# Cross attention: turned maxima in two parts, in the free columns of the score banks

### What is the reference?

```python
B, T, S, D, H = 32, 112, 375, 256, 16        # batches, queries, keys, width, heads
q1, q2 = q[..., :8], q[..., 8:]              # [B, H, T, 8]
k1, k2 = k[..., :8], k[..., 8:]              # [B, H, S, 8]
a1 = softmax(einsum('bhtd,bhsd->bhts', q1, k1) / sqrt(8))
a2 = softmax(einsum('bhtd,bhsd->bhts', q2, k2) / sqrt(8))
out = einsum('bhts,bhsd->bhtd', a1 - lam * a2, v) * 0.8
x = layernorm(x + out @ Wo.T + bo)
```

### What does the change do?

The turning of the maxima leaves the step bank. For each half of 16 units it becomes two matmuls against 56 columns of the identity each, in place of one transpose of 112. They write columns 448 to 503 of a score bank, which the scores (columns 0 to 447) leave free: parts 15 and 16 of the batch before for half 0, parts 3 and 4 for half 1. Each goes ahead of the scores of its part. ScalarE reads each piece after the exponential of the same part, and the scores two parts later wait for that read. The DMA of the row waits for both pieces. `STEP_AT` and `READ_AT` lose `row0` and `row1`, so `step` looks back to other users of the bank; `rank` no longer waits for `row1`.

```diff
-STEP_AT = {"score": (0, -2), "row1": (3, 0), "out1": (7, -1), "heads": (11, -1), "proj": (13, -1),
-           "row0": (15, 1), "out0": (18, 0), "turn": (22, -1)}
-READ_AT = {"score": (1, -2), "row1": (4, 0), "out1": (8, -1), "heads": (12, -1), "proj": (14, -1),
-           "row0": (16, 1), "out0": (19, 0), "turn": (23, -1)}
+STEP_AT = {"score": (0, -2), "out1": (7, -1), "heads": (11, -1), "proj": (13, -1), "out0": (18, 0), "turn": (22, -1)}
+READ_AT = {"score": (1, -2), "out1": (8, -1), "heads": (12, -1), "proj": (14, -1), "out0": (19, 0), "turn": (23, -1)}
+ROW_PARTS = {15: (0, 0, 1), 16: (0, 1, 1), 3: (1, 0, 0), 4: (1, 1, 0)}
+HALF = T // 2
...
-                    wait(sp, read[f"row{h}"], b + 1)
+                    wait(sp, row_read[h], 2 * (b + 1))
...
+                def row_out(b, e, h, half):
+                    p, cols = b % nb, slice(half * HALF, (half + 1) * HALF)
+                    wait(act, row_full[h], 2 * b + half + 1)
+                    wait(act, row_loaded[h][p], 16 * (b // nb))
+                    nc.scalar.activation(neg_mx[:, p, h, cols], bank_score[e % 2][0:16, 4 * T:4 * T + HALF], ACT.Copy,
+                                         scale=-1.0).then_inc(row_read[h], 1)
...
-                    if name in ("row0", "row1"):
-                        h = int(name[-1])
-                        wait(act, row_loaded[h][p], 16 * (b // nb))
-                        nc.scalar.activation(neg_mx[:, p, h], bank[0:16, 0:T], ACT.Copy, scale=-1.0).then_inc(read[name], 1)
-                    elif name == "heads":
+                    if name == "heads":
...
+                        if e in ROW_PARTS:
+                            h, half, lag = ROW_PARTS[e]
+                            if on(c + lag):
+                                row_out(c + lag, e, h, half)
...
+                def row(b, e, h, half):
+                    rows_of = slice(half * HALF, (half + 1) * HALF)
+                    wait(pe, max_read, 2 * GROUPS * b + GROUPS * (h + 1))
+                    wait(pe, probs_ready, PARTS * (b - (1 - h)) + e - 1)
+                    nc.tensor.matmul(bank_score[e % 2][0:16, 4 * T:4 * T + HALF], mx[:, b % nb, 16 * h:16 * h + 16],
+                                     ident[0:T, rows_of], start=True, stop=True).then_inc(row_full[h], 1)
+
                 def scores(b, e):
...
                     wait(pe, probs_ready, PARTS * b + e - 1)
+                    if e - 2 in ROW_PARTS:
+                        h, half, lag = ROW_PARTS[e - 2]
+                        if on(b + lag):
+                            wait(pe, row_read[h], 2 * (b + lag) + half + 1)
...
-                    wait(pe, read["row1"], min(hi + 3, B))
                     wait(pe, read["score"], min(hi + 1, B))
...
                         g, k = divmod(e, CHUNKS)
+                        if e in ROW_PARTS:
+                            h, half, lag = ROW_PARTS[e]
+                            if on(c + lag):
+                                row(c + lag, e, h, half)
                         if on(c):
                             scores(c, e)
```

More of the change, by code:

```diff
@@ L795, in cross @@
         read = {n: ph.sem(f"read_{n}") for n in names}
+        row_full, row_read = ph.sems("row_full", 2), ph.sems("row_read", 2)
         recip_ready, weight_ready, heads_ready, stats_ready, mv_ready, x_bias_ready, small_ready, y_ready = (
@@ L995, in _ @@
                                                  bias=small[:, p, 3:4]).then_inc(y_ready, 1)
-                        for name in ("row1", "heads", "row0", "turn", "score"):
+                        for name in ("heads", "turn", "score"):
                             at, lag = READ_AT[name]
```

### What does the profiler show before the change?

How to read it: one execution, slowest core, us unless ns; L and a number is a source line. 1 busy time by engine, 2 the same in 40 slices (tenths; PEclk the granted TensorE clock), 3 DMA queues, 4 the chain that set the end, 5 groups by cost and what they waited for, 6 DMA issues and landing times. The chain is left out here.

```text
span 1772.8 us, 46466 instructions
## 1 busy us (share of the span) xinstructions
PE 1562.0 (88%) x17664; PEld 1190.9 (67%) x17664; DVE 1128.9 (64%) x2617; ACT 900.8 (51%) x2175; POOL 756.5 (43%) x920
## 2 busy tenths in 40 slices
PE   4899999984899999998999999847999999999991
PEld 2677777763466666665666566526888888888891
DVE  4666666662778888778877788843444454444443
ACT  2344445443366666666666666533444444444443
POOL 6333444322755555776577557630121121212212
PEclk9999999997699999999999999977999999999996
DMA  6667676644344555554465455347777776767744
GB/s 177 195 185 196 188 196 190 190 116 95 121 135 136 138 144 141 157 152 136 137 165 150 123 146 158 109 139 267 251 239 253 248 247 244 263 232 253 279 131 175
DMA packets 205510, 318.93 MB, mean 180 GB/s; under 512 B 61001, under 2 KB 174057, under 8 KB 205289
## 3 DMA queue, kind: packets, MB, share of 16 engines
q1 hardware_dynamic: 183784, 249.78, 46.4%
q0 software_dynamic: 21504, 66.19, 12.4%
HBM read 224.52 MB, written 91.03 MB: 178 GB/s over the span
## 5 line engine op out<-in xcount | busy, mean ns | idle before, releaser
L1154 DVE TENSOR_REDUCE cross_mx<-cross_bank_max 112x2 f32<-112x750 f32 x512 | 460.4, 931 | 122.0 <-PE cross_bank_max L1273 119.6
L985 ACT ACTIVATE cross_probs<-cross_bank_score 125x448 f32<-125x448 f32 x768 | 406.4, 545 | 245.7 <-PE cross_bank_score L1263 242.9
L1263 PE MATMUL cross_bank_score<-cqst,ckst 97*125 97x448 f16 x768 | 284.4, 372 | 6.0 <-ACT cross_probs L985 2.4
L1273 PE MATMUL cross_bank_max<-ckst,cqst 96*112 96x375 f16 x1024 | 259.4, 336 | 29.9 <-DVE cross_mx L1154 22.0
L1458 POOL DMA_INDIRECT acc<-experts_y,experts_dest_i x64 | 99.3, 1551 | 433.1 <-ACT experts_y L1495 362.0
L1535 DVE TENSOR_TENSOR experts_hid<-experts_bank_h,experts_gated 128x256 f32<-128x256 f32 (+1 forms) x288 | 113.4, 394 | 260.1 <-ACT experts_gated L1484 256.7
L1569 PE MATMUL experts_bank_h<-experts_x_hi,w 128*128 128x256 f16 (+1 forms) x1536 | 236.9, 265 | 1.4 <-DVE experts_x_lo L1503 1.4
L1289 PE MATMUL cross_bank_out<-cross_probs,cross_val 125*32 125x112 f32 x6144 | 202.2, 265 | 0.1
L1569 PE MATMUL experts_bank_h<-experts_x_lo,w 128*128 128x256 f16 (+1 forms) x768 | 197.6, 265 | 0.0
L1273 PEld LDWEIGHTS cross_bank_max<-ckst,cqst 96*112 96x112 f16 x1024 | 129.7, 134 | 91.7 <-DVE cross_mx L1154 37.1
L1484 ACT ACTIVATE experts_gated<-experts_bank_h 128x256 f32<-128x256 f32 (+1 forms) x288 | 103.4, 359 | 165.9 <-PE experts_bank_h L1569 162.2
(11 more groups left out here) (245 smaller groups left out, 3034.4 us busy)
## 6 DMA issues: line engine op xcount, KB each, us to landing
w<-w_halves SPq DMA_DIRECT2D x24, 3072.0 KB, 12.4
experts_w_third<-w_halves SPq DMA_DIRECT2D x12, 3072.0 KB, 12.3
cross_ew<-in_experts POOLq DMA_DIRECT2D x32, 768.0 KB, 5.4
w_halves<-cross_ew_half POOLq DMA_DIRECT2D x32, 768.0 KB
ckst<-cross_k SPq DMA_DIRECT2D x96, 187.5 KB
cross_v<-front_v SPq DMA_DIRECT2D x24, 531.2 KB
cross_val<-cross_v SPq DMA_DIRECT2D x32, 398.4 KB
front_src<-in_ctx_t SPq DMA_DIRECT2D x24, 500.0 KB, 8.8
```

What stands on the lines that cost most here:

```text
L985: nc.scalar.activation(probs[:, e % PROBS], bank_score[e % 2][0:SC, 0:4 * T], ACT.Exp, scale=CROSS_SCALE).then_inc(probs_ready, 1)
L1154: nc.vector.tensor_reduce(mx[:, b % nb, 2 * n:2 * n + 2], bank_max[n % 2][0:T, :, 0:S], AX.X, ALU.max).then_inc(max_read, 1)
L1263: nc.tensor.matmul(bank_score[e % 2][0:SC, 0:pair_w], kst[:, p, g, k * SC:(k + 1) * SC], qst[:, p, g, :], start=True, stop=True).then_inc( ...
L1273: last = nc.tensor.matmul(bank_max[n % 2][0:T, i, 0:S], qst[0:STACK, p, u // 4, (u % 4) * T:(u % 4 + 1) * T], kst[0:STACK, p, u // 4, :], ...
```

### What were the times without the change?

| | |
|---|---|
| median of 3 runs | 1772.97 us (1768.34 to 1776.27) |
| the profiled execution's own time | 1774.57 us |
| its span | 1772.8 us, mean granted TensorE clock 0.959 |
| busy share of the span | TensorE matmuls 88%, VectorE 64%, ScalarE 51%, GpSimd 43% |
| maxima, VectorE reduces (L1154) | 460.4 us, 512 of 931 ns |
| exponentials, ScalarE (L985) | 406.4 us, 768 of 545 ns |
| scores, TensorE (L1263) | 284.4 us, 768 of 372 ns |

### What was expected?

The prediction took TensorE to set the pace where the change acts. It summed 1773 - 14 (wait removed) + 4 (matmuls, weight loads) + 1 (copies) = 1764, with a little more kept 1763 us, range 1750 to 1777.

### Did it help?

New time over old: 1.0043, so close to no change.

The changed kernel took 1780.62 us, median of 27 runs (1772.90 to 1790.21), against 1772.84 us for the kernel before in runs beside it (27 runs, 1767.58 to 1780.39): a ratio of 1.0043, 95% interval 1.0030 to 1.0056. The forecast was 1763 us.

The account below looks back on a forecast made before the run.

Parts of the forecast that it names:

- TensorE sets the pace there: Where the change acts, TensorE bounds: ScalarE sat idle 170.0 us of 500 before the exponentials, nearly all waiting for scores.
- its largest wait is the turning of half 0 behind VectorE's read of the projection: Part 15: TensorE waits until VectorE has read part 13's projection from the shared bank, 25.0 us in 30 batches.
- the sum: Whole kernel: 1773 - 14 + 4 + 1 = 1764 us, and with a little more of the wait kept 1763 us.
- Part of that gain is given back as waits for the maxima: Score banks: TensorE comes forward 0.47 us, then waits for VectorE's reduce; its waits for maxima grow by about 10 us.
- Two more small matmuls and weight loads: TensorE's turning of the maxima: estimated at 0.12 us more for a batch, 4 us in all.
- ScalarE's two more copies cost 1 us: ScalarE: at most 0.24 us each, 15 us mostly in idle time; scores two parts later wait for them; 1 us.
- the strongest way to a slower kernel: Scores wait for ScalarE's copy at four places: 30 us against 14, about 1793 us; slower by over 0.5%: 0.12.
- 14 us gained: Turning of half 0: 0.45 us of TensorE's removed wait kept in each of 32 batches.

### Why was the prediction wrong?

Terms for this part: a piece is one of the four small fp32 matmuls against the identity by which the changed kernel turns the maxima of a batch, each with a stationary operand of 16 columns; half 0 and half 1 are the two groups of 16 units whose maxima are turned apart; a late batch is one that stands between two routings, and its length is the distance between two starts of the same VectorE instruction at full granted clock.

The main cause: turning the maxima by four such pieces costs TensorE 2 x 0.69 = 1.38 us for a batch, where the two whole transposes cost 2 x 0.15 = 0.30. These 1.08 us outweigh the wait of 0.85 us that the change removes. Around half 0, whose wait went, TensorE's starts came only 0.37 us closer; around half 1, which had no such wait, they moved 0.53 us apart. The late batch grew by the difference, from 21.54 to 21.70 us, and the kernel went from 1772.84 to 1780.62 us (ratio 1.0043). With the same matmuls on an operand padded by zeros to 96 columns the kernel took 1771.34 us (1.0002 of before), which is all of the loss.

A part of the loss is granted clock. The changed kernel's 29 runs with a recorded clock had a mean of 0.957, the padded kernel's 10 had 0.959, and 23 runs of the kernel before had 0.960. Among runs at 0.959 or 0.960 the changed kernel's nine have a median of 1777.5 us and eleven of those 23 one of 1771.9, so some 5 to 6 us are there at the same clock (an estimate, from runs of different rounds) and 2 to 3 come with the lower one. The three kernels that kept narrow pieces in the score banks in both halves had 0.957 to 0.958. Why more of their time went at the lower level isn't shown.

**TensorE sets the pace there, and its largest wait is the turning of half 0 behind VectorE's read of the projection, 25.0 us in all.** Right for late batches: the wait is gone from the changed kernel's trace. In the first seven batches of the kernel before, TensorE doesn't set the pace alone (see the sum).

**Part of that gain is given back as waits for the maxima, about 10 us.** Wrong in this kernel: these waits went from 22.0 to 18.5 us. The dearer pieces filled TensorE's time before it could run into VectorE. Where the pieces were made cheap, the limit does show: with the padded operand the waits for maxima were 26.2 us, and those for the turning of the attention's output (`cross_heads`) 16.6 instead of 12.2. That is 12 us more than in the changed kernel, near the 10 that the prediction named.

**Two more small matmuls and weight loads cost 0.12 us for a batch, 4 us in all.** This is the step that failed, and by a factor of nine: 1.08 us for a batch, 35 us if all of it counted. It priced a piece as half a transpose plus a little. Three things were missed. A piece is no longer a transpose but an fp32 matmul, which the trace counts as two array instructions (256 for 128 pieces; 64 for 64 transposes before). Its weight load isn't made beside the matmul ahead of it: the piece starts 0.42 us after that matmul where 0.32 is usual, and what follows its scores starts 0.24 us after them where 0.19 is usual. And it is paid four times for a batch. Replacing the transposes in the old place by such matmuls, with nothing else changed, took 0.53 us for a batch and made the kernel 1.0147 of before. Of the three, the lost overlap weighs most. Pieces made by transposes of 64 and 48 tokens, one instruction each, saved only 0.12 us for a late batch and nothing that the times show (1779.79 us), and kept the 0.42 us. Two instructions on a padded operand saved 0.34 us for a late batch. The width alone isn't it: the whole transpose also has a 16-column operand, and its load began 0.16 us before it.

**ScalarE's two more copies cost 1 us, and the strongest way to a slower kernel is that scores wait for them.** Nothing speaks against the first; the second named the wrong rival. Making each copy twice left the time at 1779.89 us. The kernel came out slower through TensorE's own work, which the list of ways didn't hold.

**The sum.** The forecast was 14 us gained and 5 lost, 1763 us with a little more kept. Even with cheap pieces less would have been gained. In the first seven batches the kernel before, the one with pieces of 64 and 48 tokens, the one with the padded operand and the one with only half 0 moved all take 21.66 to 21.70 us, whatever TensorE saves. The saving turns up as a delay elsewhere: VectorE's small two-input step beside GpSimd's addition of the bias takes 0.27, 0.27, 0.56 and 0.68 us in these kernels, in this order, where it takes 0.17 alone, and TensorE waits for what follows it. GpSimd's work there runs without waiting for another engine from VectorE's statistics through a share of the expert weights to the addition. (The changed kernel takes 21.70 us in these batches too, but as TensorE's own work: the step takes 0.17 to 0.20 us.) With only half 0 moved the kernel took 1768.35 us (ratio 0.9990, not clear of no change). With the addition held back besides, the early batches fell to 21.17 us and the kernel to 1765.52 us (0.9966).

Left open: what sets the late batches at 21.36 us, which the padded kernel, the one with half 0 alone and the one with the addition held back share although TensorE's work differs. TensorE waits 0.7 to 0.8 us in such a batch, in the changed kernel 0.4 to 0.6. And why stretches at the lower clock come where they do: six of the eight profiled runs have two or three of them between 490 and 1160 us, one has one and one has none. All lie in batches that are longer than the others in the run without any as well, and the longest made one batch 5 us longer.

The Trainium skill bears on both mechanisms. Its page "TensorEngine Tiling (Array Packing)", section "Key Properties", says: "Changing tiling mode (not just tile) drains the TensorE". It doesn't say that a narrow stationary operand changes the mode by itself. If it does for fp32 matmuls, a piece between operands of 112 and 125 columns pays on both sides; the traces fit that (0.42 us ahead of the piece with 16 columns, 0.32 with 96), but no view shows a mode, and the whole transpose of 16 columns shows 0.32 us. Its page "SBUF — State Buffer", section "Who interferes with whom", says that VectorE and GpSimd share a pair of ports under an exclusive lock, and that a VectorE instruction with two inputs in SBUF contends with a GpSimd instruction that reads SBUF. The trace agrees (0.69 us beside the addition, 0.17 alone, both ending within 0.04 us).

### What carries over to other kernels?

Price a small matmul by the starts of its neighbours, not by its columns: one fp32 matmul with a 16-column stationary operand among wide ones cost 0.34 us here, and padded with zeros 0.14. A whole transpose with the same 16 columns cost 0.15. When a transpose is cut into pieces, check that the pieces are still transposes over the full array. And before counting a removed wait as a gain, look whether the distance between two batches is the same in kernels with different work on the busiest engine, while that engine's waits differ; if so, something else sets it.

### What did the runs show of the hardware that was not expected?

- A longer weight load was cheaper in the stream: 163 ns for 96 columns, begun 0.16 us before its matmul, against 95 ns for 16 columns, begun with it.
- The fp32 matmuls of the weighing, whose stationary operand has 32 columns, show the same two amounts in the kernel before: they start 0.29 us after the scores, where maxima start after 0.19, and the scores behind them are followed after 0.24 us instead of 0.19.
- A VectorE operation on 112 x 16 elements with two inputs took 0.64 to 0.69 us where it overlapped GpSimd's addition (0.74 us), and 0.18 us in the median.
- 0.76 us more ScalarE work for a batch, between the exponentials and the release of a score bank, cost nothing that the times show.
